# Attention stage of an eight-core layer stack: key mask, down-bias split and running sums placed on other engines

### Which function is being tuned?

```python
q = jax.nn.softmax(q, axis=-1) * Hs ** (-0.5)
k_exp = jnp.exp(k - jnp.max(k, axis=2, keepdims=True))
k_exp_cumsum = jnp.cumsum(k_exp, axis=2)
kv_outer = jnp.einsum('bhtc,bhtd->bhtcd', k_exp, v)
kv_cumsum = jnp.cumsum(kv_outer, axis=2)
kv = kv_cumsum / (k_exp_cumsum[..., None] + 1e-09)
xo = jnp.einsum('bhtc,bhtcd->bhtd', q, kv)
# experts: the down bias b2 enters here
y = y + gatew[:, e:e + 1] * (h @ w2[e].T + b2[e])
```

### What was edited?

- Wrapped keys: the multiplication of the first 8 columns of `kexpT` by a 0/1 mask (`mask_keys`, VectorE) is gone. Instead `all_keys` adds, by a small matmul with `jmat`, a term of -1e30 to the wrapped keys ahead of the maximum and the exponential.
- Down bias: VectorE computes only the negative mean, at the end of t = 1 instead of the whole split at the end of t = 3. The subtraction and the split into three bf16 parts go to GpSimd, at the head of its work for tiles 3, 4 and 5.
- Running sum: the add of row 3 (`EARLY`) goes from VectorE to GpSimd for tiles 3 to 8 (for tile 2 VectorE keeps it). VectorE keeps the last add (row 4).
- Key sums at the queries: ScalarE copies them at the end of the step before rather than early in the step.
- TensorE takes the three `before` terms first and the `tri` term of `upto` last.

```diff
@@ GpSimd
+            def split_down_bias(part):
+                rows = slice(0, PARTS * KP)
+                if part == 0:
+                    pool.wait_ge(s("b2_mean"), 1)
+                    link(pl.tensor_scalar(b2_tmp[rows, :], b2_raw[rows, :], wmean[rows, 51:52], None, ALU.add))
+                link(pl.tensor_copy(b2_part[:, part, :], b2_tmp[rows, :]))
+                if part < PARTS - 1:
+                    link(pl.tensor_tensor(b2_tmp[rows, :], b2_tmp[rows, :], b2_part[:, part, :], ALU.subtract))
+                else:
+                    pool.sem_inc(s("b2_split"), 1)
             def turned_outers(t):
                 n = t - NO
+                if 0 < n <= PARTS:
+                    split_down_bias(n - 1)
...
                 for r in range(EARLY, BLOCK - WANT + 1):
-                    outer(t, r, single_at(r)).then_inc(s("place_done"), 1)
+                    product = outer(t, r, single_at(r))
+                    if r == EARLY and n:
+                        link(product)
+                        pl.tensor_tensor(acc, acc, single_at(r), ALU.add).then_inc(s("place_done"), 1)
+                    else:
+                        product.then_inc(s("place_done"), 1)
@@ ScalarE
-                if more and t + 1 >= NO:
-                    sums_at_queries(t + 1)
...
                 if more:
                     query_scaled(t + 1)
+                if ahead:
+                    sums_at_queries(t + 2)
@@ TensorE
                 for h in range(2):
-                    t_ = mm(bank[:, 2 + h, :], wk, xT[0][:, h * TILE:(h + 1) * TILE], start=True, stop=True)
+                    to = bank[:, 2 + h, :]
+                    t_ = mm(to, wk, xT[0][:, h * TILE:(h + 1) * TILE], start=True, stop=True)
+                    if b:
+                        pe.wait_ge(s("wrapped_done"), 1)
+                        t_ = mm(to.rearrange("p (r j) -> p j r", j=J)[:, 0, :], jmat, wrapped[:, h * CH:(h + 1) * CH],
+                                start=False, stop=True, skip_group_check=True)
...
-                    pe.wait_ge(s("upto_done"), t - NO + 1)
-                    for h, at in enumerate(halves):
-                        ge(pe, s("prod_done"), 2 * (g - 1) + h + 1)
-                        mm(bank[:, h, :], tri, upto[t % 2][:, at], start=True, stop=False)
                     for w in range(1, WANT):
                         pe.wait_ge(s("place_done"), LATE * (t - NO) + BLOCK - WANT + 1 - EARLY + w)
                         for h, at in enumerate(halves):
-                            t_ = mm(bank[:, h, :], before, product_at(t, w)[:, at], start=False, stop=(w == WANT - 1))
-                            if w == WANT - 1:
-                                t_.then_inc(s("window_ps"), 1)
+                            if w == 1:
+                                ge(pe, s("prod_done"), 2 * (g - 1) + h + 1)
+                            mm(bank[:, h, :], before, product_at(t, w)[:, at], start=(w == 1), stop=False)
+                    pe.wait_ge(s("upto_done"), t - NO + 1)
+                    for h, at in enumerate(halves):
+                        mm(bank[:, h, :], tri, upto[t % 2][:, at], start=False, stop=True).then_inc(s("window_ps"), 1)
@@ VectorE
-            def mask_keys(b):
...
-                v_.tensor_tensor(kexpT[:, 0:BLOCK], kexpT[:, 0:BLOCK], mask, ALU.mult).then_inc(
-                    s("keys_masked"), 1)
+            def wrapped_keys():
+                dve.wait_ge(s("small_in"), 16 * 7)
+                v_.tensor_scalar(wrapped[:], kept, 1.0, WRAPPED * P, ALU.subtract, ALU.mult).then_inc(s("wrapped_done"), 1)
...
-            def split_down_bias():
+            def mean_down_bias():
                 rows = slice(0, PARTS * KP)
                 dve.wait_ge(s("small_in"), 16 * 7)
                 link(v_.reduce_sum(wmean[rows, 50:51], b2_raw[rows, :], axis=AX))
-                link(v_.tensor_scalar(wmean[rows, 51:52], wmean[rows, 50:51], -1.0 / P, None, ALU.mult))
-                link(v_.tensor_scalar(b2_tmp[rows, :], b2_raw[rows, :], wmean[rows, 51:52], None, ALU.add))
-                for part in range(PARTS):
-                    link(v_.tensor_copy(b2_part[:, part, :], b2_tmp[rows, :]))
-                    if part < PARTS - 1:
-                        link(v_.tensor_tensor(b2_tmp[rows, :], b2_tmp[rows, :], b2_part[:, part, :], ALU.subtract))
+                v_.tensor_scalar(wmean[rows, 51:52], wmean[rows, 50:51], -1.0 / P, None, ALU.mult).then_inc(s("b2_mean"), 1)
...
-                        if t + 2 < NF:
-                            mask_keys(batch_of(t + 2))
...
-                    if foreign and more and c == 1:
-                        add_place(t + 1, EARLY)
...
-                if t == 3:
-                    split_down_bias()
+                if t == 1:
+                    mean_down_bias()
```

More of the change, by code:

```diff
@@ L38 @@
 LOW = -3.0e38
+WRAPPED = 1.0e30
 NEWTON = 3
@@ L164, in stack_model @@
         sel = sb("sel", [PARTS * KP, PAIRS, P], BF16)
+        wrapped = sb("wrapped", [P, BLOCK])
         eps_c = sb("eps_c", [P, 1])
@@ L1106, in turn_kexp @@
                 ge(pe, s("zs_done"), t)
-                pe.wait_ge(s("keys_masked"), b + 1)
+                pe.wait_ge(s("kexpT_done"), b + 1)
                 for i, half in list(enumerate(key_parts(t)))[parts[0]:parts[-1] + 1]:
@@ L1352, in experts_down @@
                     ge(pe, s("spare_read"), now)
+                    if t == 0:
+                        pe.wait_ge(s("b2_split"), 1)
                     mm(to, cmat_r[:], t_hi[k][:], start=True, stop=False)
@@ L1573, in key_max, with key_sums @@
                 v_.tensor_scalar(kmin, kmax, -1.0, None, ALU.mult).then_inc(s("kmax_done"), 1)
-            def mask_keys(b):
+            def wrapped_keys():
+                dve.wait_ge(s("small_in"), 16 * 7)
+                v_.tensor_scalar(wrapped[:], kept, 1.0, WRAPPED * P, ALU.subtract, ALU.mult).then_inc(s("wrapped_done"), 1)
+            def key_sums(b):
                 dve.wait_ge(s("kexpT_done"), b + 1)
-                if b == 1:
-                    dve.wait_ge(s("small_in"), 16 * 7)
-                mask = kept if b else one_c[:].broadcast_to([P, BLOCK])
-                v_.tensor_tensor(kexpT[:, 0:BLOCK], kexpT[:, 0:BLOCK], mask, ALU.mult).then_inc(
-                    s("keys_masked"), 1)
-            def key_sums(b):
-                dve.wait_ge(s("keys_masked"), b + 1)
                 ge(dve, s("z_ps"), 0 if b == 0 else b + NO - 1)
@@ L1605, in add_place @@
                 else:
-                    dve.wait_ge(s("place_added"), t - NO + 1)
+                    if t == NO:
+                        dve.wait_ge(s("place_added"), 1)
                     v_.tensor_tensor(acc, acc, single_at(r), ALU.add).then_inc(s("upto_done"), 1)
@@ L1803, in _ @@
             query_shift(0)
-            mask_keys(0)
             key_sums(0)
@@ L1823, in _ @@
                         query_shift(1)
+                        wrapped_keys()
                         key_max(1)
                     if c == (0 if t else 1):
-                        if t + 2 < NF:
-                            mask_keys(batch_of(t + 2))
                         if more:
```

### Where does the old version spend its time?

One profiled execution on the slowest core, in us unless ns is written; L12 is line 12 of the kernel. 1 busy time (PEld: TensorE's weight loads), 2 busy tenths in 40 slices (PEclk: granted clock), 3 DMA queues, 4 the chain that ended last, 5 costly groups with the idle time before them and its releaser, 6 DMA issues.

```text
span 572.9 us, 6610 instructions; the slowest of 8 cores (569.1 to 572.9 us)
## 1 busy us (share of the span) xinstructions
PE 489.4 (85%) x2000; PEld 322.4 (56%) x2000; DVE 455.7 (80%) x671; ACT 256.2 (45%) x422; POOL 350.9 (61%) x322
## 2 busy tenths in 40 slices
PE   4886849989399988785999999898899979988797
PEld 3553525464255454233776777675676556756575
DVE  0699897979999998966589868887867787888733
ACT  0352424352324262313445565444355724544986
POOL 3449779997929998900356676668585636555100
PEclk7898798989889998997799999998999988999799
DMA  8710100010101000100000000000000000000001
GB/s 226 250 38 1 37 2 5 33 37 1 38 0 38 0 0 2 37 0 1 0 1 1 0 2 0 1 1 1 1 1 1 1 0 2 0 2 0 1 1 37
DMA packets 3074, 11.42 MB, mean 20 GB/s; under 512 B 416, under 2 KB 1008, under 8 KB 2784
## 3 DMA queue, kind: packets, MB, share of 16 engines
q1 hardware_dynamic: 2448, 9.84, 5.6%
q0 software_dynamic: 304, 0.51, 0.4%
q10 hardware_dynamic: 288, 0.66, 0.4%
HBM read 10.49 MB, written 0.52 MB: 19 GB/s over the span
## 4 chain that ended last, share of the span: by engine, by line
PE 44%; DVE 33%; issue 11%; ACT 5%; POOL 4%; DMA 2%; DVEq 0%; ACTq 0%; POOLq 0%
PE bank L1309 5%; PE bank L1310 5%; PE bank L1311 5%; PE bank L1173 4%; DVE work L1875 3%; DVE work L1589 3%; PE bank L1161 3%; DVE work L1884 3%; PE bank L1083 2%; DMA shape_c<-in_shape_c 2%; POOL h_lo L621 2%; PE bank L1340 2%; DVE work L1660 2%; DVE prod_b L1655 2%; PE bank L1156 1%
## 5 line engine op out<-in xcount | busy, mean ns | idle before, releaser
L621 POOL TENSOR_TENSOR h_lo<-work,h_hi 128x512 fp32r<-128x512 f32 x81 | 105.3, 1302 | 121.0 <-ACT h_hi L863 113.3
L937 ACT ACTIVATE work<-bank,vec 128x512 f32<-128x512 f32 x81 | 55.6, 686 | 86.3 <-PE bank L1311 86.0
L1875 DVE SCALAR_TENSOR_TENSOR work<-bank,vec,work 128x512 f32<-128x512 f32 x81 | 60.8, 750 | 30.6 <-ACT work L937 18.9
L1309 PE MATMUL bank<-t_hi,w_lo 128*128 128x512 f32 x162 | 79.9, 493 | 0.0
L1310 PE MATMUL bank<-t_lo,w_hi 128*128 128x512 f32 x162 | 66.2, 409 | 0.0
L1311 PE MATMUL bank<-t_hi,w_hi 128*128 128x512 f32 x162 | 66.0, 407 | 0.0
L523 POOL TENSOR_TENSOR x<-work 128x1024 f32<-128x1024 f32 x26 | 53.1, 2043 | 18.4 <-issue 6.8
L863 ACT ACTIVATE h_hi<-work 128x512 fp32r<-128x512 f32 x81 | 50.6, 625 | 25.4 <-DVE work L1884 15.9
L523 POOL TENSOR_TENSOR work<-work 128x1024 f32<-128x1024 f32 x23 | 53.1, 2326 | 13.4 <-ACT work L695 9.3
L1884 DVE TENSOR_TENSOR work<-work,bank 128x512 f32<-128x512 f32 x72 | 49.5, 687 | 13.1 <-PE bank L1340 9.7
L1173 PE MATMUL bank<-work,shape_c 128*128 128x512 f32 x60 | 30.7, 636 | 12.1 <-DVE work L1655 11.3
(11 more groups left out here) (325 smaller groups left out, 1126.4 us busy)
## 6 DMA issues: line engine op xcount, KB each, us to landing
xT<-in_keys_x SPq DMA_DIRECT2D x8, 512.0 KB, 3.6
x<-in_token_x SPq DMA_DIRECT2D x1, 1792.0 KB, 23.1
x<-in_w_moe SPq DMA_DIRECT2D x1, 1728.0 KB, 18.4
x<-in_token_x SPq DMA_DIRECT2D x1, 512.0 KB, 10.0
tern_w<-in_tern_w SPq DMA_DIRECT2D x1, 512.0 KB, 3.4
out<-work SPq DMA_DIRECT2D x4, 128.0 KB, 1.9
w_l<-in_w_l SPq DMA_DIRECT2D x1, 458.0 KB, 23.0
shape_c<-in_shape_c ACTq DMA_DIRECT2D x1, 384.0 KB, 12.0
```

What stands on the lines that cost most here:

```text
L621: pl.tensor_tensor(h_lo[v % DEEP][:], hid[v % DEEP], h_hi[v % DEEP][:].bitcast(F32), ALU.subtract).then_inc(s("h_lo_done"), 1)
L937: a.activation(silu[v % DEEP], bank[:, v % 2, :], ACT.Silu, bias=vcol("b1", u) if u < PAIRS else vcol("sb1")).then_inc(s("silu_done"), 1)
L1309: mm(to, w_lo[:, blk, :], hi, start=start, stop=False)
L1875: v_.scalar_tensor_tensor(upb[v % DEEP], bank[:, 2 + v % 2, :], vcol("b3", u) if u < PAIRS else vcol("sb3"), silu[v % DEEP], ALU.add, ALU. ...
```

### What were the times without the change?

| | |
|---|---|
| median of 3 runs | 576.11 us (575.58 to 576.67) |
| the profiled execution | 576.48 us, span 572.9 us |
| spans of the 8 cores | 569.1 to 572.9 us |
| TensorE, VectorE, ScalarE, GpSimd busy | 85%, 80%, 45%, 61% of the span |
| chain that ended last, by engine | PE 44%, DVE 33%, issue 11%, ACT 5%, POOL 4% |

### What did the forecast say?

GpSimd was taken to bound the foreign tiles: starting near 90 us, six tiles of 25.7 and 1.5 us of bias end near 246, and the last tile begins near 248.5, about as before; hence 576.3 us, range 571.5 to 580.5.

### Did it help?

Change in run time: +0.56%.

The changed kernel takes 579.39 us (median of 4, 579.08 to 579.90) against 576.27 us of before: ratio 1.0056, 95% interval 1.0039 to 1.0074. It is 0.56% slower. Its profiled execution took 579.90 us, with a span of 578.0 us. A few executions fall into a slower state of the chip, with a lower granted clock on one die; the medians given here leave them out.

The account below looks back on a forecast made before the run.

Parts of the forecast that it names:

- likeliest case: Whole kernel: 576.3 us, the last tile beginning within half a microsecond of before; within 0.2% had chance 0.25.
- GpSimd takes over as the bound, and the large saving on VectorE turns into waiting for it: Foreign tiles: VectorE's saving, alone 10 + 6 x 3 us, becomes waiting for GpSimd.
- A tile of GpSimd grows to about 25.7 us: Foreign tiles: one add of 2.36 us lifts GpSimd's steady tile from about 23.2 us of work to about 25.7.
- The bias mean arrives near 89 us, since mask and key sums save 2 us ahead of it: Before tile 3: early key sums and no mask save about 2 us, so GpSimd's tile begins near 90 us.
- GpSimd's last product ends near 246 us: End of the foreign tiles: six tiles of 25.7 and 1.5 us of bias end near 246, against 240.38 before.
- TensorE needs only 2.7 us behind it, by the new order (the early sum last): Ahead of tile 8: only the last product and early sum remain, about 2.7 us, so it begins near 248.5.
- Everything behind the attention is unchanged: After the last tile begins, near 248.5 us: the rest of the kernel stays as before.
- The way to slower: Foreign tiles: port contention stretches GpSimd's added add, a microsecond more per tile; with no gain ahead of 85 us, 582 us.

### Why the prediction's range held and its likeliest case did not

The main cause, measured: GpSimd became the bound of the foreign tiles. With the add of row 3 moved to it, its tile of products is 25.9 us, above the old period of 24.5 us. Putting that one add back on VectorE brought the changed kernel from 579.4 to 570.6 us. The second cause: GpSimd stood 6.2 us for the bias mean before its work for tile 3; computing the mean one step earlier alone gave 572.5 us. With both the kernel took 567.4 us, 1.5% faster than before. Against the kernel before, on the mean of the eight cores: GpSimd's products of tile 3 begin 7.9 us later (84.4 to 92.3), take the same 154.8 us as before, since the added adds filled the waits that VectorE's lighter load had freed, and tile 8 follows 2.9 us sooner behind them (6.9 to 4.0); that is the 5.0 us by which tile 8 is late.

The prediction was 576.3 us, no change, with a range of 571.5 to 580.5 us; measured were 579.4 us, so the range held and the likeliest case was 3.1 us too low. Step by step:

- **GpSimd takes over as the bound, and the large saving on VectorE turns into waiting for it.** Right. VectorE did 22 us less work in all, and the kernel got slower; GpSimd is busy 146.75 of 150 us between 95 and 245 us.
- **A tile of GpSimd grows to about 25.7 us.** Right: 25.9 us. One mechanism behind it is in the trace: products that take 1.95 us alone took 2.94 us (at 218.15 us) beside VectorE's last add and 3.93 us (at 221.04 us) beside its scan. The Trainium skill, SBUF — State Buffer, section "SBUF: two separate sides", says that VectorE and GpSimd hold a shared pair of ports in turn, the one for its whole instruction while the other stands, when VectorE reads two inputs from SBUF. The trace agrees: VectorE's SBUF-to-SBUF add took 2.95 us beside GpSimd and 1.22 us at its shortest in the kernel before, while its products that read PSUM stayed near 0.7 us.
- **The bias mean arrives near 89 us, since mask and key sums save 2 us ahead of it.** This is the step that failed. It was ready at 92.30 us. The upstream saving did not come: on core 4 VectorE's operation just ahead of the mean begins at 90.22 us, against 90.28 before. One cost that ate it stands in the trace: VectorE waited 1.56 us, up to 34.43 us, before the first masked key maximum for TensorE, which in turn waited for VectorE to make the table of wrapped keys. GpSimd's products of tile 3 began at 93.94 us where the forecast had 90. That is 3.9 of the 4.5 us by which tile 8 came later than forecast (252.95 against 248.5). About 1.6 us of it is this core's own: on the mean of the eight cores the products began at 92.3 and tile 8 at 251.1 us, 2.3 and 2.6 us later than forecast.
- **GpSimd's last product ends near 246 us.** It ended at 248.84 us, the late start carried through less 1 us.
- **TensorE needs only 2.7 us behind it, by the new order (the early sum last).** It took 4.1 us (3.3 to 4.8 us on the eight cores). TensorE had stood still for 5.97 us before the products of tile 8, and the granted clock of the next 4 us was 0.50, the 1.2 GHz level. The size was off, the mechanism right: with the old order, in the kernel with the add back on VectorE, tile 8 began 4.7 us later and the kernel took 574.8 instead of 570.6 us.
- **Everything behind the attention is unchanged.** Right for the slowest core: tile 8 began 5.0 us later, and the span was 5.1 us longer. Over all cores the part behind took 324.7 to 325.2 us before and 322.4 to 325.3 us after.
- **The way to slower** was named as a stretched add on GpSimd. It was not that: the add took 2.36 us, unstretched, in all six tiles. The other half of that way, no gain ahead of 85 us, did come true. What made the kernel slower than forecast was that GpSimd's row of work began late.

What the parts are worth was also measured on the kernel before: the bias split alone on GpSimd with its 6.2 us wait took 575.4 us (ratio 0.9989, interval 0.9971 to 1.0007), the same with the mean a step earlier 568.8 us. So 10 us of bias work taken off VectorE were worth nothing as long as GpSimd had to wait for the mean, because GpSimd's products filled the stretch in any case.

Not tried: the mask part alone, and the key sums copied early alone. That the mask's first use costs a wait of 1.56 us is read from the trace, not from a run.

### What carries over to other kernels?

When two engines of a pipeline are both busy nine tenths of the time, an operation moved from one to the other pays only up to the slack of the receiver; price the receiver's period, not the giver's saving. On the engine that becomes the bound, a wait at the head of its row comes through whole at the end: give it what it needs a step earlier. Terms of a sum that are there early go first into the accumulator, the late one last; here that was worth 4.3 us.

### What did the runs show of the hardware?

The casts and subtractions of 96x128 elements that take 1.85 to 2.40 us on VectorE beside a busy GpSimd (the cast at 145.07 us took 2.40) take 0.29 and 0.41 us on GpSimd itself in the changed kernel. It goes both ways: with the add back on VectorE two of the same casts took 2.28 and 1.28 us on GpSimd (at 115.68 and 140.00 us), each ending within 0.2 us of the end of the VectorE operation beside it (the scan from 114.98, the add from 138.27 us). So the small operations here were priced by the instruction of the other engine that was in their way, not by their size. And one and the same add is not worth its duration when it is moved: leaving GpSimd it freed 2.4 us of work there, but only 1.45 us of time in a steady tile, as on VectorE it stretched the GpSimd product beside it from 1.95 to 2.93 us.
